# Moving the causal mask of key-major attention scores from GpSimd selects after the exponential to TensorE matmuls ahead of it

## The chip, the cores and the metric

One core of one Trainium2 chip runs the whole program. Times are microseconds of device time unless marked ns. The kernel before takes 647.46 (median of 3 runs, 642.65 to 654.04).

## The reference, cut to what matters

```python
x = L0_attn_x                                  # (8, 512, 128)
xn = layernorm(x)
# attention: 16 heads of 8, causal
q, k, v = rope(xn @ Wq + bq), rope(xn @ Wk + bk), xn @ Wv + bv
scores = where(causal, finfo.min, q @ k.T / sqrt(8))
attn = softmax(scores) @ v @ Wo + bo
# experts: top 2 of 8, 128 -> 512 -> 128
ffn = sum over the two chosen experts of share * (gelu(xn @ w1[e] + b1[e]) @ w2[e] + b2[e])
out = x + attn + ffn
```

## The kernel before, in words

Attention goes over 8 batches of 512 tokens, and in each over NI = 4 groups i of G = 4 heads. The scores of a group are computed twice. Query-major scores ("S", into the PSUM banks `wk`, two slots) are made one batch ahead and serve only for the row maxima: TensorE multiplies (L1147), adds the causal mask by a bf16 matmul of an identity with `maskb` into the same bank (L1157), and VectorE reduces (L860, L858 in `maxima`). Key-major scores ("T", into the ring of three PSUM banks `st`) come from L1136, with the row maxima already inside the contraction; ScalarE takes their exponential into `probs` (L713), and `weigh` (L1173) multiplies them with the values in the group after.

A group has six pairs (`PAIRS`). Pair `at` handles two heads, h = 0 and 1, and one of three chunks of keys (`CHUNKS[at % 3]`): key tile 0 against 512 queries, key tile 1 against 384, or key tiles 2 and 3 against 256 and 128. Only the first 128 queries of a key tile hold entries above the diagonal. For these GpSimd zeroes the exponentials above the diagonal with `affine_select`: one instruction for a pair of chunk 0 or 1 (L617), two for one of chunk 2 (L622), 8 to a group and 256 in all. `weigh` waits on their count, `masked` (L1163).

The order of each engine is written out by hand. TensorE, in `step` of its block, L1277 to L1298: for each pair the scores of T (this batch) and S (the next batch) in turns, on different quarters of the array's rows; then in pairs 0 to 2 `weigh` for the group before; in pairs 3 and 4 of groups 0 and 1 the projections of q and k for the batch after next (L1193); `turn_attn` in group 2 (L1209), `project_out` in group 3 (L1216), the transposes of the outputs before pair 5 (L1183), `project_v` before pair 5 of group 3 (L1200). In pair 1 TensorE first turns the negated maxima of the group before (L1120) and for that waits on `nm_done` (L1119). A pair's T matmuls wait until ScalarE has emptied the ring (L1114). `st_full` is counted at each head's last T matmul (L1140), that is ahead of the S matmuls of the same pair's last piece and of the S masks.

ScalarE, L716 to L740: six `exps`, each two exponentials; after pair 2 the copy of the weighed sums (L686); after pairs 3 and 4 the projections of q and k (`evac_qk`, L652).

VectorE, L1065 to L1087: six `maxima`; after the one of pair 5 it closes the group with two small operations on `nm` (L864 and L865, which count `nm_done`), and from batch 4 on adds four expert results to `acc` (`add_expert`, L1062). In pair 1 it copies the turned maxima (L874, L876), in pair 2 of groups 1 and 2 it splits q or k in two parts (L828, L830).

GpSimd, L606 to L636, works through one group at a time: the eight selects; in groups 0 and 1 the rotation of q or k of the batch after next (`rope_qk`, L545, L546, L548), which waits only for ScalarE's L652; then five indirect scatters of the routing (L596, groups 0 to 12) or, from batch 4 on, four indirect gathers (L603), each of which waits until VectorE has added the result four places back.

SyncE's queue issues, in order, the stores and loads of the row maxima (`put_mrows`, L436 and L443), the stacking of q and k (`stack`, L431, which waits for `split`), and around the experts the loads and stores of expert blocks (L465, L490). The experts (72 blocks of 128 tokens) run between batches 3 and 4; their loop touches no mask.

Of the kernel before, what the change touches and what calls it, by code (L numbers as in the profile page):

```python
# [12 lines left out]
BF16 = mybir.dt.bfloat16  # L28
# [7 lines left out]
P = 128  # L36
# [27 lines left out]

# [9 lines left out]

def routing_tables():

# [4 lines left out]

def pair_at(at):


    return divmod(PAIRS - 1 - at, 3)


class Batch:

# [11 lines left out]

def slots_of(n):


# [18 lines left out]

def ring_of(n):

# [11 lines left out]

# [5 lines left out]

# [9 lines left out]

def _s(i):
    return [("S", i, p) for p in range(PAIRS)]

# [9 lines left out]

# [11 lines left out]


def block_kernel(nc, x, wqkv, qkb, vb, wo, ob, rope, gw, w1, w2, b2, route, out):
    ctx = ExitStack()
    with ctx:
# [42 lines left out]


# [39 lines left out]

# [57 lines left out]
        masked = sem("masked")  # L328
# [60 lines left out]

# [118 lines left out]
        def _(pool):  # L508
# [6 lines left out]
            def root(b):  # L515
# [10 lines left out]
                                    compare_op=ALU.is_ge, fill=NEG, base=0, channel_multiplier=1).then_inc(pool_consts_set, 1)  # L526
            pool.wait_ge(ident_ready, 1)
# [43 lines left out]

# [34 lines left out]
            def step(b):  # L606
                for i in range(NI):
                    gpar = i % 2
                    period = NI * b.n + i
                    for u in range(PAIRS):  # L610
                        c, gp = u % 3, u // 3
                        pool.wait_ge(st_free, ring(("T", i, u, 1), b) + 1)
                        at = CHUNK_AT[c]
                        if c < 2:
                            v = probs[gpar][:, 2 * gp:2 * gp + 2, at:at + P]
                            pat = [[0, 2], [1, P]]
                            nc.gpsimd.affine_select(out=v, in_=v, pattern=pat, compare_op=ALU.is_ge, fill=0.0,  # L617
                                                    base=0, channel_multiplier=-1).then_inc(masked, 1)
                        else:
                            for k in range(2):  # L620
                                v = probs[gpar][:, 2 * gp:2 * gp + 2, at + 256 * k:at + 256 * k + P]
                                last = nc.gpsimd.affine_select(out=v, in_=v, pattern=[[0, 2], [1, P]],  # L622
                                                               compare_op=ALU.is_ge, fill=0.0, base=0,
                                                               channel_multiplier=-1)
                                last.then_inc(masked, 1)
# [17 lines left out]

# [139 lines left out]

# [202 lines left out]

# [33 lines left out]

# [22 lines left out]

# [51 lines left out]

        @block.tensor
        def _(pe):
# [6 lines left out]
            def scores(b, key_b, i, at, where=None, turns=None, beside=None):  # L1104

# [22 lines left out]
                for piece in range(2):  # L1130
                    if piece < len(by_k):
                        col, kt, width = by_k[piece]
                        q, k = stack_q[beside.n % 2], stack_k[beside.n % 2]
                        for h in range(2):
# [3 lines left out]
                                                    start=True, stop=True, skip_group_check=True)  # L1138
                            if piece == len(by_k) - 1:
                                last.then_inc(st_full, 1)  # L1140
# [205 lines left out]
            turn_attn(Batch(NB - 1), None, "epi")  # L1346
            project_out(Batch(NB - 1), None, "epi")


# [37 lines left out]
```

## Time and profile before

| | us |
|---|---|
| median of 3 runs (lowest, highest) | 647.46 (642.65, 654.04) |
| profiled execution, span from its first to its last instruction | 645.2 |
| up to the first key-major scores | 0 to 88.6 |
| batches 0 to 3 | 88.6 to about 288 |
| experts | about 289 to 443 |
| batches 4 to 7 and the end | 443.5 to 645.2 |
| busy: PE, DVE, ACT, POOL | 523.8, 442.3, 327.1, 309.9 |
| mean granted clock of PE | 0.885 |

The profiled execution's own time is not among the numbers given; only its span is. PE is TensorE's matmuls, DVE is VectorE, ACT ScalarE, POOL GpSimd, and SPq the queue of SyncE. A line L1136 is line 1136 of the kernel before.

### The profile page before, as it was taken

To read this page: it belongs to the slowest core of one execution; us is meant where nothing else is said; L and a number is where in the kernel's file an instruction comes from. 1 tells how busy PE (TensorE), PEld (TensorE's weight loads), DVE (VectorE), ACT (ScalarE), POOL (GpSimd) and SP (SyncE) were. 2 spreads that over 40 slices of the span, in tenths; PEclk is the share of its full clock that TensorE was granted. 3 is DMA by queue.
4 is the path that set the end of the run, shared out by engine and by line. 5 is a ranking of instruction groups with operands and counts; after the bars stand their busy time and mean duration, and the time that the engine had idled before them with its cause. 6 is when DMAs were issued, how large, how long until landed. Compare 5 with 4: busy or idle time off the path is not lost.

```text
span 645.2 us, 13013 instructions
## 1 busy us (share of the span) xinstructions
PE 523.8 (81%) x4132; PEld 310.1 (48%) x4132; DVE 442.3 (69%) x863; ACT 327.1 (51%) x829; POOL 309.9 (48%) x475
## 2 busy tenths in 40 slices
PE   2658679699779879875999999999878778888893
PEld 1323223233334333335999999995334334334342
DVE  7988886658747667862566666665798888886221
ACT  1301026447536546643666666666645555656640
POOL 5392146968867878820000000001775775766842
PEclk9858558879979889987999999999979989999757
DMA  7184400231231142463222222220013104201105
GB/s 207 34 233 147 112 5 15 59 101 42 59 91 50 37 111 59 164 216 98 58 67 69 65 66 68 65 66 24 18 47 102 41 21 103 68 24 35 33 17 146
DMA packets 57793, 49.10 MB, mean 76 GB/s; under 512 B 8464, under 2 KB 46864, under 8 KB 57616
## 3 DMA queue, kind: packets, MB, share of 16 engines
q1 hardware_dynamic: 50272, 34.10, 19.4%
q0 software_dynamic: 4096, 8.40, 4.6%
q10 hardware_dynamic: 3376, 5.97, 2.7%
q8 instruction: 27, 0.44, 0.3%
q14 instruction: 22, 0.18, 0.1%
HBM read 17.51 MB, written 16.25 MB: 52 GB/s over the span
## 4 chain that ended last, share of the span: by engine, by line
PE 42%; DVE 20%; POOL 18%; issue 8%; DMA 4%; ACT 3%; SPq 3%; DVEq 1%; POOLq 0%; ACTq 0%
PE st L1310 10%; POOL xg_dram L596 7%; DVE nm L860 6%; PE po L1173 6%; PE st L1136 6%; PE po L1319 5%; PE wk L1157 4%; PE st L1319 4%; DVE acc L1062 3%; POOL probs L622 3%; POOL probs L617 2%; DVE part L860 2%; SPq L431 2%; DMA m_dram<-mrow 2%; PE st L1193 2%
## 5 line engine op out<-in xcount | busy, mean ns | idle before, releaser
L713 ACT ACTIVATE probs<-st 128x384 f32<-128x384 f32 (+1 forms) x384 | 180.9, 524 | 157.8 <-PE st L1136 152.2
L617 POOL TENSOR_SCALAR_AFFINE_SELECT probs<-probs 128x256 f32<-128x256 f32 x128 | 51.7, 421 | 188.5 <-ACT probs L713 188.2
L1136 PE MATMUL st<-stack 32*128 32x512 f32 (+3 forms) x512 | 100.2, 426 | 38.8 <-ACT probs L713 19.2
L860 DVE TENSOR_REDUCE nm<-wk 128x2 f32<-128x1024 f32 (+1 forms) x97 | 108.1, 1130 | 18.4 <-PE wk L1157 17.9
L1147 PE MATMUL wk<-stack 32*128 32x512 f32 (+3 forms) x512 | 98.5, 423 | 20.4 <-DVE nm L860 14.9
L1173 PE MATMUL po<-probs,v 128*32 128x512 f32 (+3 forms) x1024 | 100.7, 494 | 13.5 <-POOL probs L617 13.3
L753 ACT ACTIVATE scratch<-st,scratch 128x128 f32<-128x128 f32 x288 | 82.1, 368 | 48.2 <-PE st L1310 47.0
L1136 PEld LDWEIGHTS st<-stack 32*128 32x128 f32 x512 | 48.2, 199 | 112.9 <-issue 55.4
L1157 PE MATMUL wk<-maskb,identb 128*128 128x256 bf16 (+1 forms) x384 | 92.0, 326 | 0.0
L1310 PE MATMUL st<-scratch 128*128 128x128 f32 x576 | 82.0, 287 | 2.2 <-DVE scratch L1024 1.6
L1310 PEld LDWEIGHTS st<-scratch 128*128 128x128 f32 x576 | 72.5, 198 | 5.6 <-DVE scratch L1024 4.1
L622 POOL TENSOR_SCALAR_AFFINE_SELECT probs<-probs 128x256 f32<-128x256 f32 x128 | 49.7, 410 | 50.0 <-ACT probs L713 50.0
L860 DVE TENSOR_REDUCE part<-wk 128x6 f32<-128x768 f32 x64 | 61.2, 957 | 17.4 <-PE wk L1157 12.2
L596 POOL DMA_INDIRECT xg_dram<-xn_room,place x64 | 63.4, 991 | 17.6 <-issue 17.3
L603 POOL DMA_INDIRECT yg<-y_dram,place x64 | 61.3, 958 | 20.8 <-issue 13.0
L1147 PEld LDWEIGHTS wk<-stack 32*128 32x128 f32 x512 | 47.5, 203 | 31.3 <-DVE nm L860 18.7
L858 DVE TENSOR_REDUCE nm<-wk 128x2 f32<-128x768 f32 x31 | 29.6, 954 | 29.8 <-PE wk L1157 29.8
L1024 DVE COPY scratch<-xn_room 128x516 f32 x72 | 30.8, 429 | 28.0 <-issue 28.0
L1173 PEld LDWEIGHTS po<-probs,v 128*32 128x32 f32 x1024 | 25.1, 116 | 48.1 <-issue 18.8
L1028 DVE COPY w_e<-probs 128x640 f32 x72 | 35.5, 494 | 11.7 <-DMA probs<-in_b_dram 1.8
L1157 PEld LDWEIGHTS wk<-maskb,identb 128*128 128x128 bf16 x384 | 22.5, 100 | 40.3 <-issue 33.1
L1062 DVE SCALAR_TENSOR_TENSOR acc<-yg,share,acc 128x128 f32<-128x128 f32 x64 | 33.5, 524 | 11.5 <-DMA yg<-y_dram,place 5.2
(113 smaller groups left out, 676.0 us busy)
## 6 DMA issues: line engine op xcount, KB each, us to landing
stack<-halves SPq DMA_DIRECT2D x64, 128.0 KB
xg_dram<-probs SPq DMA_DIRECT2D x12, 384.0 KB, 4.7
xg<-xg_dram SPq DMA_DIRECT2D x72, 64.0 KB, 1.8
y_dram<-scratch SPq DMA_DIRECT2D x72, 64.0 KB, 1.6
stack<-halves SPq DMA_DIRECT2D x64, 64.0 KB
xn_room<-in_w_dram ACTq DMA_DIRECT2D x1, 2064.0 KB, 8.8
acc<-in_x_dram SPq DMA_DIRECT2D x8, 256.0 KB, 6.0
stack<-zeros SPq DMA_DIRECT2D x32, 64.0 KB
```

The source lines that it names most:

```text
L596: nc.gpsimd.indirect_dma_start(xg_dram[:, :], bass.IndirectOffsetOnAxis(place[:, c, t:t + 1], 0), xn[:, t, :], None).then_inc(tokens_scatt ...
L603: nc.gpsimd.indirect_dma_start(yg[:, n % YB, :], None, y_dram[:, :], bass.IndirectOffsetOnAxis(place[:, c, t:t + 1], 0)).then_inc(results_ ...
L617: nc.gpsimd.affine_select(out=v, in_=v, pattern=pat, compare_op=ALU.is_ge, fill=0.0, base=0, channel_multiplier=-1).then_inc(masked, 1)
L622: last = nc.gpsimd.affine_select(out=v, in_=v, pattern=[[0, 2], [1, P]], compare_op=ALU.is_ge, fill=0.0, base=0, channel_multiplier=-1)
L713: nc.scalar.activation(probs[i % 2][:, 2 * gp + h, at:at + w], st[:, n % ST_BANKS, 0:w], ACT.Exp, scale=SCALE).then_inc(st_free, 1)
L753: last = nc.scalar.activation(h[k.p][:, c, :], h_ps[k.p][:, c * P:c * P + P], ACT.Gelu, bias=w1_e[k.p][:, F + c:F + c + 1])
L860: nc.vector.tensor_reduce(dst, src, AX.X, ALU.max, negate=True).then_inc(wk_free[w], 1)
L1136: last = nc.tensor.matmul(st[:, (n + h) % ST_BANKS, col:col + width], k[r, i, kt * P:kt * P + P], q[r, i, kt * P:S], start=True, stop=True ...
L1147: nc.tensor.matmul(out, q[r, i, j * P:j * P + P], k[r, i, 0:width], start=piece == 0, stop=False, skip_group_check=True)
L1157: last = nc.tensor.matmul(diag, identb[:, :], mask, start=False, stop=True, skip_group_check=True)
L1173: last = nc.tensor.matmul(po[32 * g:32 * g + 32, kt * P:S], v32[b.n % 2][:, kt, 4 * i + g, :], probs[i % 2][:, g, o:o + w], start=kt == 0, ...
L1310: last = nc.tensor.matmul(h_ps[k.p][:, c * P:c * P + P], w1_e[k.p][:, c * P:c * P + P], xgT[k.p][:, :], start=True, stop=True)
```

## The change

TensorE adds a mask to the T scores before the exponential. A new tile `maskt` (128 by 2 by 128, bf16) holds -1e38 below its diagonal in key-major order and 0 elsewhere; GpSimd makes it in the prologue with a memset and a select. In each pair, after the pieces of T and S and ahead of the S masks, one bf16 matmul per head of the identity with `maskt` goes into the pair's T bank, 128 columns wide for chunks 0 and 1 and 256 for chunk 2. `st_full` is counted at these matmuls. GpSimd's eight selects of a group and its waits for the exponentials are gone, with the counter `masked`; `weigh` waits on `st_free` instead, that is on ScalarE's exponentials themselves.

```diff
+            nc.gpsimd.memset(maskt[:, :, :], 0.0).then_inc(maskt_set, 1)
+            pool.wait_ge(maskt_set, 1)
+            nc.gpsimd.affine_select(out=maskt[:, :, :], in_=maskt[:, :, :], pattern=[[0, 2], [1, P]],
+                                    compare_op=ALU.is_ge, fill=NEG, base=0, channel_multiplier=-1).then_inc(maskt_set, 1)
...
             def step(b):
                 for i in range(NI):
-                    gpar = i % 2
                     period = NI * b.n + i
-                    for u in range(PAIRS):
-                        c, gp = u % 3, u // 3
-                        pool.wait_ge(st_free, ring(("T", i, u, 1), b) + 1)
-                        at = CHUNK_AT[c]
-                        if c < 2:
-                            v = probs[gpar][:, 2 * gp:2 * gp + 2, at:at + P]
-                            pat = [[0, 2], [1, P]]
-                            nc.gpsimd.affine_select(out=v, in_=v, pattern=pat, compare_op=ALU.is_ge, fill=0.0,
-                                                    base=0, channel_multiplier=-1).then_inc(masked, 1)
-                        else:
-                            for k in range(2):
-                                v = probs[gpar][:, 2 * gp:2 * gp + 2, at + 256 * k:at + 256 * k + P]
-                                last = nc.gpsimd.affine_select(out=v, in_=v, pattern=[[0, 2], [1, P]],
-                                                               compare_op=ALU.is_ge, fill=0.0, base=0,
-                                                               channel_multiplier=-1)
-                                last.then_inc(masked, 1)
                     if i < 2 and b.n + 2 < NB:
                         rope_qk(b.plus(2), i)
...
                                                     k[r, i, kt * P:kt * P + P], q[r, i, kt * P:S],
-                                                    start=True, stop=True, skip_group_check=True)
-                            if piece == len(by_k) - 1:
-                                last.then_inc(st_full, 1)
+                                                    start=piece == 0, stop=False, skip_group_check=True)
...
+                if by_k:
+                    for h in range(2):
+                        room = st[:, (n + h) % ST_BANKS, :]
+                        if at % 3 < 2:
+                            diag, mask = room[:, 0:P], maskt[:, 0, :]
+                        else:
+                            diag, mask = room.rearrange("p (a t) -> p a t", a=2)[:, :, 0:P], maskt[:, :, :]
+                        nc.tensor.matmul(diag, identb[:, :], mask, start=False, stop=True,
+                                         skip_group_check=True).then_inc(st_full, 1)
                 if by_q:
...
             def weigh(b, i, tiles):
-                pe.wait_ge(masked, b.at(8 * (NI * b.n + i) + (5 if tiles[-1] == 0 else 6 if tiles[-1] == 1 else 8), 8 * NI))
+                pe.wait_ge(st_free, ring(("T", i, 3 + min(tiles[-1], 2), 1), b) + 1)
```

## Rows read from the trace of the kernel before

**Rows 1.** The page: busy us of each engine, share of the span, instructions.
```profile
PE 523.8 (81%) x4132; PEld 310.1 (48%) x4132; DVE 442.3 (69%) x863; ACT 327.1 (51%) x829; POOL 309.9 (48%) x475
```

**Rows 2.** The page: the chain that ended last, by engine.
```profile
PE 42%; DVE 20%; POOL 18%; issue 8%; DMA 4%; ACT 3%; SPq 3%; DVEq 1%; POOLq 0%; ACTq 0%
```

**Rows 3.** Timeline of PE, batches 0 to 3: start, length, what, idle before.
```profile
112.89 0.50 PE L1136 MATMUL st<-stack 32*128 32x512 f32 x2 [0.45 <-ACT probs L713]
...
119.75 0.50 PE L1136 MATMUL st<-stack 32*128 32x512 f32 x2
...
152.94 0.50 PE L1136 MATMUL st<-stack 32*128 32x512 f32 x2 [0.45 <-ACT probs L713]
...
153.38 0.50 PE L1157 MATMUL wk<-maskb,identb 128*128 128x384 bf16 x2
153.81 1.07 PE L1173 MATMUL po<-probs,v 128*32 128x512 f32 x8
...
154.70 0.38 PE L1120 MATMUL wk<-ident,nm 128*16 128x128 f32 x2
...
158.03 0.49 PE L1136 MATMUL st<-stack 32*128 32x512 f32 x2
...
175.53 0.49 PE L1136 MATMUL st<-stack 32*128 32x512 f32 x2 [0.42 <-ACT probs L713]
...
179.25 1.93 PE L1173 MATMUL po<-probs,v 128*32 128x512 f32 x8 [2.79 <-POOL probs L617]
...
186.28 0.49 PE L1136 MATMUL st<-stack 32*128 32x512 f32 x2
...
263.00 0.49 PE L1136 MATMUL st<-stack 32*128 32x512 f32 x2 [0.45 <-ACT probs L713]
...
268.85 0.50 PE L1136 MATMUL st<-stack 32*128 32x512 f32 x2
```

**Rows 4.** Timeline of ACT, around the start of group 1 of batch 1.
```profile
151.40 0.69 ACT L652 ACTIVATE scratch<-st,qkb_sb 128x512 f32<-128x512 f32 x1 [0.58 <-PE st L1193]
152.20 0.87 ACT L713 ACTIVATE probs<-st 128x384 f32<-128x384 f32 x2
```

**Rows 5.** Timeline of POOL, the first rotation after that.
```profile
153.87 1.28 POOL L545 TENSOR_TENSOR scratch<-scratch,rope_sb 128x512 f32<-128x512 f32 x1
```

**Rows 6.** Timeline of DVE: small operations on nm, and the additions of expert results.
```profile
47.53 1.17 DVE L864 COPY nm<-part 128x4 f32<-128x4 f32 x1
48.62 1.31 DVE L865 TENSOR_TENSOR nm<-part 128x4 f32<-128x4 f32 x1
...
153.52 0.41 DVE L864 COPY nm<-part 128x4 f32<-128x4 f32 x1
...
505.72 4.46 DVE L1062 SCALAR_TENSOR_TENSOR acc<-yg,share,acc 128x128 f32<-128x128 f32 x4
...
534.81 1.71 DVE L1062 SCALAR_TENSOR_TENSOR acc<-yg,share,acc 128x128 f32<-128x128 f32 x4
```

**Rows 7.** Timeline of PE in batches 4 and 5: the longest waits for VectorE.
```profile
473.61 0.47 PE L1136 MATMUL st<-stack 32*128 32x128 f32 x2 [4.09 <-DVE nm L860]
...
526.42 0.33 PE L1136 MATMUL st<-stack 32*128 32x128 f32 x2 [3.10 <-DVE nm L860]
```

**Rows 8.** Timeline of PE in batch 7: groups 1, 2 and 3.
```profile
595.98 0.50 PE L1136 MATMUL st<-stack 32*128 32x512 f32 x2 [0.67 <-ACT probs L713]
...
603.41 0.50 PE L1136 MATMUL st<-stack 32*128 32x512 f32 x2 [0.67 <-ACT probs L713]
...
604.71 1.22 PE L1173 MATMUL po<-probs,v 128*32 128x512 f32 x8 [0.80 <-POOL probs L617]
...
615.53 0.80 PE L1136 MATMUL st<-stack 32*128 32x512 f32 x2 [0.67 <-ACT probs L713]
```

**Rows 9.** Timeline of SyncE's queue in batch 3: start, length, what.
```profile
271.02 2.52 SPq L431 DMA_DIRECT2D stack<-halves  x4
```

**Rows 10.** The chain of waits ahead of the experts, its last transfer: start, length.
```profile
301.20 2.15 DMA xg<-xg_dram
```

More of the change, by code:

```diff
@@ L228, in block_kernel @@
         maskb = sb("maskb", [P, 5, P], BF16)
+        maskt = sb("maskt", [P, 2, P], BF16)
         w1_sb = xn_room
@@ L327, in block_kernel @@
         st_free = sem("st_free")
-        masked = sem("masked")
+        maskt_set = sem("maskt_set")
         pv_done = sem("pv_done")
@@ L1247, in _ @@
             pe.wait_ge(pool_consts_set, 5)
+            pe.wait_ge(maskt_set, 2)
             first_scores(0)
```

## The prediction

> **What bounds the kernel now.** I read the page first. TensorE is busy for 81% of the span, VectorE for 69%, GpSimd for 48% [rows 1], and the chain that ended last lies 42% on TensorE, 20% on VectorE and 18% on GpSimd [rows 2]. The reader is to see two things: nothing but TensorE is near its limit, so that work added to it counts almost in full, and GpSimd, with half of its time free, is nevertheless in the chain. The timelines say why. In batches 0 to 3 GpSimd runs the scatters of one group ahead of the selects of the next, and `weigh` comes to wait for a select: TensorE stands still for 2.79 in group 3 of batch 1 [rows 3]. An undisturbed stretch from pair 0 to pair 3 takes 158.03 - 152.94 = 5.09. The one with that wait takes 186.28 - 175.53 = 10.75, since the matmuls behind the wait run at half the granted clock (a `weigh` of eight takes 1.93 where it took 1.07) [rows 3]. Seven stretches of groups 2 and 3 in batches 0 to 3 are lengthened, the first 119.75 - 112.89 = 6.86, the last 268.85 - 263.00 = 5.85 [rows 3]; the seven together are 22.4 longer than seven times 5.09. In batches 4 and 5 the long waits are for VectorE, three of them, the first 4.09, the last 3.10 and the one between as long as that [rows 7]. VectorE is then late because its four additions take 4.46 while GpSimd rotates, and 1.71 while it doesn't [rows 6].
>
> **The change part by part.** All is summed against the span, 645.2.
>
> *The new matmuls.* There are 384: 256 of 128 columns and 128 of 256. The two S masks of a pair, 768 columns together, hold TensorE from 153.38 to 153.81, 0.43 [rows 3]. At 2.4 GHz 768 columns stream in 0.32, so 0.11 is paid once for the run of masks. The new ones join that run: 2 x 0.053 for a pair of chunk 0 or 1 and 2 x 0.107 for chunk 2, 0.85 for a group. No row shows a bf16 matmul of 128 columns; the bounds are 0.053 (streaming alone; less is excluded, the columns must pass) and 0.11 (if each paid what the run now pays once). I take 0.053, because the two masks of 384 follow each other without a gap, and keep 0.11 for the range; over the groups it would add 12.
>
> What lies on the path of the 0.85: in groups 0 and 1 pair 4 already waits about 0.2 for ScalarE's copy of the projections, which hides its 0.11, leaving 0.75. In group 2 VectorE has the split to do and sets the pace from pair 1 to pair 5, so only pairs 0, 1 and 5 count, 0.43. Group 3 pays 0.85. Batches 0 to 2: 3 x 2.78 = 8.3. Batch 3: 0.75 + 0.75 + 0.43 = 1.9 and no more, since from group 2 on the experts' start hangs on SyncE's queue: it begins stacking at 271.02, when the split is done, and the block that TensorE then waits for is fetched from 301.20 to 303.35 [rows 9, 10], while TensorE is out of attention work by about 288. Batches 4 and 5: VectorE's additions hold up pair 2 in most groups and hide pairs 0 and 1, 4.0 for the eight groups. Batch 6: 2.3. Batch 7 has no S masks to join. A pair there pays 0.06 more for the change from scores to mask, and in its three uncovered hand-overs (pair 3 to 4, 4 to 5, 5 to 0) the next pair waits for an exponential that now starts a mask later, 0.1 to 0.25: 1.1 a group, 4.5 in all. Sum: 8.3 + 1.9 + 4.0 + 2.3 + 4.5 = 21.0.
>
> A rule that speaks against this: the trace has masks of 384 columns with no gap between them [rows 3]. The Trainium skill, in "TensorE: Matmul & The Clock Gate", section "Back-to-back issue gap", puts a sustained stream of weight load and matmul pairs of 128 columns at about 81 ns each. No run here shows that yet; by it the 256 narrow matmuls would cost 28 ns more each, an estimated 6 of exposed time, and the forecast below would be about 649.
>
> *The later hand-over to ScalarE.* `st_full` now comes after the S matmuls and the mask. T and S matmuls run side by side (both start at 152.94 and the masks at 153.38 [rows 3]), so only the mask's own time is added; it is in the sums above. ScalarE has the room: 0.87 for two exponentials of 384 [rows 4].
>
> *The selects go.* The 22.4 of the seven stretches end, and so does the wait of 0.80 in batch 7 [rows 8]: -23.2. What is late next there is again TensorE itself.
>
> *GpSimd's rotation moves forward.* It waited behind the selects of its group and started at 153.87 [rows 5]. Now only the copy of the projections holds it, which runs from 151.40 for 0.69 [rows 4]; so it will start at about 152.16 and run 1.28 three times, to 156.0. VectorE's L864 and L865 fall into that time: L864 started at 153.52 [rows 6] and will be ready about 0.2 later. In the prologue, with GpSimd's additions running back to back, these two took 1.17 and 1.31 instead of some 0.4 and 0.2 [rows 6]: each waited for the end of one GpSimd operation. So L864 ends with the second rotation operation (about 154.8) and L865 with the third (156.2). TensorE needs both: the turning of the maxima, at 154.70 before [rows 3], would be due at 155.0 and comes at 156.2. That is a new wait of 1.2, with T and S of pair 1 and everything behind it in TensorE's queue. It can happen where a rotation was just issued: groups 1 and 2 of batches 0 to 3 and group 1 of batch 4, nine; in group 1 of batch 0 the half clock shifts the two apart. 8 x 1.2 = 9.6. Bounds: 0, if L864 slips in after the first rotation operation (it misses that gap by 0.3), and 1.9 each, the whole delay of VectorE.
>
> *The additions in batches 4 and 5.* The three waits of 4.09, 3.10 and 3.10 shrink, because the rotation ends 1.8 earlier, but L864 and L865 come first and the additions after: a wait of 1.2 at pair 1 and about 1.0 at pair 2 stay. 10.3 - 3 x 2.2 = 3.7 gained.
>
> *The clock in batch 7.* Group 1 takes 603.41 - 595.98 = 7.43, group 2, after the wait of 0.80, takes 615.53 - 603.41 = 12.1 [rows 8], the matmuls behind the wait at half clock, and group 3 as long. The hand-over waits of about 0.7 were there in group 1 too and the clock held. Without the 0.80 I take it to hold for groups 2 and 3: 12.1 - 7.4 - 0.8 - 0.4 (for group 2's own transposes) = 3.5, and 4.3 in group 3: -7.8. Bounds 0 and -7.8.
>
> *At nothing:* the memset and select for `maskt`, about 0.8 of GpSimd in the prologue, lie ahead of an rstd that VectorE takes up only 2 later; without that cover they cost 0.8. Scatters and gathers start earlier and none is waited for.
>
> Sum: 645.2 + 21.0 - 23.2 + 9.6 - 3.7 - 7.8 = 641.1. The median is 2.3 above the span of the profiled execution, whose own time isn't shown; I carry that over: 643. That is 0.7% less than 647.46.
>
> **The rivals.** *A, faster: the rotation passes between VectorE's operations.* For it: the gap is missed by only 0.3 of 1.28. Against it: the new masks push L864 further into the second operation. The 9.6 go, and about 1.2 in each of the three addition groups: 643 - 13.2 = 630.
>
> *B, slower: the clock falls in the new waits.* In groups 1 and 2 of batches 0 to 4 TensorE waits 0.45 for ScalarE at pair 0 [rows 3] and then 1.2 at the turning, twice in each batch. A fall cost 10.75 - 5.09 - 2.79 = 2.9 beside its wait in batch 1 [rows 3]. In eight groups that is 23, and batch 7 then keeps its half clock, 7.8: 643 + 31 = 674; it decides from about five falls (643 + 15). Against it: in batches 0 to 3 TensorE waited 1.7 elsewhere with the clock held.
>
> *C, no gain: each new matmul pays 0.11.* 643 + 12 = 655. For it: no row has one so narrow; against it: the masks of 384 stream without a gap.
>
> **How the numbers follow.** My forecast, 643, has 0.5; C 0.17, A 0.2, B 0.13. The range for 8 in 10 reaches to A at 629 and past C to 662, where part of batch 7's clock gain is lost as well. The median can be told from no change at about 2%, 634.5 to 660.4. Faster by more: A, 0.2. Slower by more: B and an edge of C, 0.15. Within: 0.65.
>
> **What would show it.** The new matmuls start 0.05 apart, and TensorE's busy time grows by 20 to 28. No wait of L1173 for GpSimd is left. The rotation starts within 0.1 of the end of L652, and the next L864 and L865 take over 0.8 each. L1120 waits about 1.2 in eight or nine groups. Group 2 of batch 7 takes about 8. The forecast is wrong if L864 stays short (then A), if the granted clock is low in groups 1 and 2 (B), or if the masks start 0.1 apart (C).

## The result, and the profile after

The kernel after takes 626.51 (median of 4 runs, 624.0 to 634.07), the kernel before beside it 645.06 (median of 4, 641.49 to 654.04). The ratio is 0.9681, with a 95% interval of 0.9607 to 0.9755: 3.2% faster, by more than can be mistaken for no change. (Medians here hold every run; ratios leave out disturbed runs of both kernels, so the two can differ.) The forecast was 643.0 with a range of 629 to 662. It was wrong. In size the nearest rival is A, at 630, and the measured time lies 3.5 below that too.

Lines have moved: L1073 is the T matmul (L1136 before), L1082 S (L1147), L1091 the new mask, L1100 the S mask (L1157), L1115 `weigh` (L1173), L1057 the turning of the maxima (L1120), L808 and L809 the two small operations on `nm` (L864, L865), L1003 the additions (L1062), L509, L510 and L512 the rotation (L545, L546, L548).

The page of the kernel after: busy time of each engine, and the chain that ended last, by engine.

```profile
PE 526.3 (84%) x4516; PEld 328.4 (53%) x4516; DVE 434.0 (69%) x863; ACT 328.1 (53%) x829; POOL 211.6 (34%) x221
...
PE 63%; DVE 18%; ACT 5%; issue 5%; DMA 4%; SPq 2%; DVEq 1%; POOL 1%; POOLq 0%; ACTq 0%
```

Beside [rows 1, 2]: TensorE has 384 instructions more, but its busy time grew by 2.5 only. GpSimd fell from 18% of the chain to 1%, and TensorE rose from 42% to 63%.

Where the time went is read from windows of both kernels. First the kernel before: batches 0 to 3 (from group 1 of batch 0 to the start of group 3 of batch 3), batches 4 to 6, batch 7 to the end. The columns are the window, its length, busy time and instructions of each engine, the granted clock of TensorE, the share of the DMA engines, GB/s.

```profile
102.34:274.33 171.99, 144.07 (x1229) 61.53 (x1230) 119.83 (x190) 96.66 (x200) 135.37 (x200) 0.92 0.25 74
443.52:588.28 144.76, 119.25 (x1061) 53.48 (x1062) 122.37 (x196) 81.82 (x168) 94.51 (x150) 0.95 0.19 50
...
588.28:645.20 56.92, 40.96 (x270) 19.39 (x270) 15.74 (x41) 26.77 (x56) 32.17 (x54) 0.71 0.23 61
```

The same windows of the kernel after:

```profile
102.92:260.77 157.85, 144.86 (x1396) 71.42 (x1397) 121.62 (x190) 97.19 (x200) 91.95 (x88) 1.00 0.28 81
430.23:572.36 142.13, 122.98 (x1204) 61.72 (x1205) 114.32 (x196) 82.26 (x168) 57.67 (x56) 1.00 0.19 51
...
572.36:624.60 52.24, 38.00 (x318) 18.27 (x318) 13.75 (x41) 26.81 (x56) 19.18 (x20) 0.89 0.24 67
```

The first window is 14.1 shorter, the second 2.6, the third 4.7; with +0.9 in the prologue and around the experts that makes the 20.6 between the two spans (645.2 and 624.6). In the first window TensorE ran 167 more instructions and was busy only 0.8 longer, as the granted clock rose from 0.92 to 1.00: at full clock the masks fit into what the waits for the selects, and the half clock behind them, had taken.

The timeline of the kernel after around the start of group 2 of batch 1, all engines, shows the place of the prediction's largest error:

```profile
157.87 1.26 POOL L509 TENSOR_TENSOR scratch<-scratch,rope_sb 128x512 f32<-128x512 f32 x1 [1.27 <-ACT scratch L597]
...
158.85 0.49 PE L1073 MATMUL st<-stack 32*128 32x512 f32 x2 [0.46 <-ACT probs L658]
...
159.09 1.27 POOL L510 TENSOR_TENSOR scratch<-scratch,rope_sb 128x512 f32<-128x512 f32 x1
...
159.29 0.28 PE L1091 MATMUL st<-maskt,identb 128*128 128x128 bf16 x2
...
159.41 0.49 PE L1100 MATMUL wk<-maskb,identb 128*128 128x384 bf16 x2
159.43 0.96 DVE L808 COPY nm<-part 128x4 f32<-128x4 f32 x1
...
159.83 1.06 PE L1115 MATMUL po<-probs,v 128*32 128x512 f32 x8
...
160.30 0.15 DVE L809 TENSOR_TENSOR nm<-part 128x4 f32<-128x4 f32 x1
160.38 1.22 DVE L804 TENSOR_REDUCE nm<-wk 128x2 f32<-128x1024 f32 x1
160.44 1.27 POOL L512 TENSOR_TENSOR scratch<-scratch 128x512 f32<-128x512 f32 x1
...
160.71 0.38 PE L1057 MATMUL wk<-ident,nm 128*16 128x128 f32 x2
```

L808 waits for the end of the rotation's second operation, as forecast, here and in the six other groups of batches 0 to 3 behind a rotation (0.96 in all seven). L809 does not wait for the third: it runs in 0.15 and ends at 160.45, 0.26 before the turning L1057 starts, which has waited for nothing. Grouped over the whole kernel, the turnings waited 1.0 in 64 instructions, and in batches 0 to 3 L809 took 157 ns as a mean of 14:

```profile
L1057 PE MATMUL wk<-ident,nm 128*16 128x128 f32 x64 | 12.9, 286 | 1.0 <-ACT probs L658 0.7 <-ACTq L722 0.3
```

```profile
L808 DVE COPY nm<-part 128x4 f32<-128x4 f32 x14 | 7.9, 566 | 0.5
L809 DVE TENSOR_TENSOR nm<-part 128x4 f32<-128x4 f32 x14 | 2.2, 157 | 0.0
```

Then the additions of batches 4 and 5 and the waits of TensorE for the maxima behind them, against 4.46 for four and waits of 4.09, 3.10 and again 3.10 before [rows 6, 7]. VectorE:

```profile
455.39 2.53 DVE L1003 SCALAR_TENSOR_TENSOR acc<-yg,share,acc 128x128 f32<-128x128 f32 x4
467.09 1.71 DVE L1003 SCALAR_TENSOR_TENSOR acc<-yg,share,acc 128x128 f32<-128x128 f32 x4
...
491.81 2.52 DVE L1003 SCALAR_TENSOR_TENSOR acc<-yg,share,acc 128x128 f32<-128x128 f32 x4
```

TensorE:

```profile
459.20 0.33 PE L1073 MATMUL st<-stack 32*128 32x128 f32 x2 [1.51 <-DVE nm L804]
...
495.62 0.33 PE L1073 MATMUL st<-stack 32*128 32x128 f32 x2 [1.49 <-DVE nm L804]
...
508.50 0.33 PE L1073 MATMUL st<-stack 32*128 32x128 f32 x2 [1.49 <-DVE nm L804]
```

### The profile page after: what moved, and what is told of

Read it like the earlier page. It is cut to its first block, busy times and chain, and to the rows that moved or that the text cites. A ratio compares the mean times of both kernels' runs of the same rounds, so it can differ in the third digit from the quotient of the medians.

```text
span 624.6 us, 13527 instructions
## 1 busy us (share of the span) xinstructions
PE 526.3 (84%) x4516; PEld 328.4 (53%) x4516; DVE 434.0 (69%) x863; ACT 328.1 (53%) x829; POOL 211.6 (34%) x221
## 4 chain that ended last, share of the span: by engine, by line
PE 63%; DVE 18%; ACT 5%; issue 5%; DMA 4%; SPq 2%; DVEq 1%; POOL 1%; POOLq 0%; ACTq 0%
PE po L1115 11%; PE st L1073 10%; PE st L1253 10%; PE st L1091 7%; DVE nm L804 6%; PE wk L1100 6%; PE po L1262 5%; PE st L1262 4%; PE st L1135 4%; ACT probs L658 3%; PE wk L1082 2%; DMA m_dram<-mrow 2%; DVE part L804 1%; SPq L391 1%; DVE xn_room L751 1%
## 5 line engine op out<-in xcount | busy, mean ns | idle before, releaser
L1073 PE MATMUL st<-stack 32*128 32x512 f32 (+3 forms) x512 | 93.3, 399 | 31.2 <-ACT probs L658 19.0
L1082 PE MATMUL wk<-stack 32*128 32x512 f32 (+3 forms) x512 | 95.5, 411 | 20.1 <-DVE nm L804 14.8
L509 POOL TENSOR_TENSOR scratch<-scratch,rope_sb 128x512 f32<-128x512 f32 x14 | 17.7, 1264 | 252.5 <-ACT scratch L597 252.4
L1073 PEld LDWEIGHTS st<-stack 32*128 32x128 f32 x512 | 44.8, 185 | 97.4 <-ACT probs L658 54.1
L1115 PE MATMUL po<-probs,v 128*32 128x512 f32 (+3 forms) x1024 | 89.5, 446 | 0.0
L1100 PE MATMUL wk<-maskb,identb 128*128 128x256 bf16 (+1 forms) x384 | 87.1, 311 | 0.0
L1082 PEld LDWEIGHTS wk<-stack 32*128 32x128 f32 x512 | 46.0, 197 | 31.5 <-DVE nm L804 18.7
L1091 PE MATMUL st<-maskt,identb 128*128 128x128 bf16 (+1 forms) x384 | 62.4, 245 | 0.0
L1091 PEld LDWEIGHTS st<-maskt,identb 128*128 128x128 bf16 x384 | 21.9, 97 | 36.4 <-issue 28.7
L1262 PE MATMUL st<-w_e,scratch 128*128 128x128 f32 x288 | 39.0, 279 | 0.4 <-ACT scratch L698 0.4
L1115 PEld LDWEIGHTS po<-probs,v 128*32 128x32 f32 x1024 | 23.7, 109 | 28.4 <-issue 22.2
L1262 PE MATMUL po<-w_e,scratch 128*128 128x128 f32 x288 | 38.1, 275 | 0.4 <-issue 0.4
```

Source lines behind the costliest of these rows:

```text
L1073: last = nc.tensor.matmul(st[:, (n + h) % ST_BANKS, col:col + width], k[r, i, kt * P:kt * P + P], q[r, i, kt * P:S], start=piece == 0, sto ...
L1082: nc.tensor.matmul(out, q[r, i, j * P:j * P + P], k[r, i, 0:width], start=piece == 0, stop=False, skip_group_check=True)
L1091: nc.tensor.matmul(diag, identb[:, :], mask, start=False, stop=True, skip_group_check=True).then_inc(st_full, 1)
L1100: last = nc.tensor.matmul(diag, identb[:, :], mask, start=False, stop=True, skip_group_check=True)
L1115: last = nc.tensor.matmul(po[32 * g:32 * g + 32, kt * P:S], v32[b.n % 2][:, kt, 4 * i + g, :], probs[i % 2][:, g, o:o + w], start=kt == 0, ...
L1262: last = nc.tensor.matmul(y_ps[k.p][:, 0:D], h[k.p][:, c, :], w2_e[k.p][:, c * D:c * D + D], start=c == 0, stop=c == FC - 1)
```

## The experiments

A "stretch" is the time from the T scores of pair 0 to those of pair 3, a "group" that from pair 0 to the pair 0 of the next. The kernel after has, in batches 1 and 2, groups of 11.32, 11.32, 10.51 and 12.56. Ratios are to the kernel before on the same chip.

**The masks left out, and twice.** The first kernel drops L1084 to L1092 and ends each pair with its own T matmul, so that keys above the diagonal stay unmasked. The second adds:

```diff
+                        nc.tensor.matmul(diag, identb[:, :], mask, start=False, stop=False, skip_group_check=True)
                         nc.tensor.matmul(diag, identb[:, :], mask, start=False, stop=True,
```

> The kernel after without the 384 mask matmuls on the key-major scores; st_full is counted at each head's last T matmul, as before the change. The key-major scores stay unmasked, so the attention is not causal in the weighing. Theory (the gain of the change is the end of the selects' lateness, and the new matmuls cost what they stream, about 0.8 a group): a group of batches 1 and 2 takes 10.55 instead of 11.32, the median falls by about 20 to 606. Rival (the new matmuls fill waits of TensorE and cost almost nothing): within 3 of 626.5.

> The kernel after with every mask matmul on the key-major scores issued twice (the second adds -1e38 once more, which changes no exponential). Theory (each costs its streaming, 0.053 for 128 columns and 0.107 for 256, exposed but for pair 4): 0.8 more a group, 12.1 instead of 11.3, about 22 more in all, 649. Rival (a fixed price of 0.11 for each matmul of 128 columns with its own weight load): 1.3 or more a group, about 660. Rival (they fill waits): under 632.

Without masks 615.19 (610.12 to 616.43), ratio 0.9518 [0.9426, 0.961]; with masks twice 641.84 (639.26 to 650.82), ratio 0.9929 [0.9888, 0.997]. In the profiles (spans 612.8 and 641.7) the plain group is 10.55 without masks, 11.32 with one set and 11.98 with two: 0.77 for the first, 0.66 for the second. The first window is 149.7 long without masks and 157.85 with them, so that masks cost 8.2 there; batches 4 to 6 take 136.6 and 142.1, 5.5. Against the kernel before, the one without masks gains 22.3 in batches 0 to 3 and 8.1 in batches 4 to 6. In batch 7 it gains 0.4 only, and takes 4.3 more than the kernel with masks: the clock fell there (shown below). That is most of why its median missed the 606 expected of it. With masks twice it came out 7 below the 649 expected: beside the kernel after, the three windows grew by 9.5, 6.3 and 1.2; in the last of them, batch 7, the clock stayed up. The timeline of the kernel with masks twice shows what a narrow mask costs:

```profile
165.15 0.23 PE L1091 MATMUL st<-maskt,identb 128*128 128x128 bf16 x1
165.21 0.22 PE L1092 MATMUL st<-maskt,identb 128*128 128x128 bf16 x1
165.27 0.22 PE L1091 MATMUL st<-maskt,identb 128*128 128x128 bf16 x1
165.32 0.22 PE L1092 MATMUL st<-maskt,identb 128*128 128x128 bf16 x1
165.38 0.49 PE L1101 MATMUL wk<-maskb,identb 128*128 128x384 bf16 x2
```

Four of 128 columns take 165.38 - 165.15 = 0.23, 0.058 each. That is 0.005 above the streaming alone, and rival C (0.11 each) is out. The Trainium skill, "TensorE: Matmul & The Clock Gate", section "Back-to-back issue gap", has about 81 ns for a sustained pair of weight load and 128-column matmul and about 56 for an isolated one; this run of four with one stationary operand has 58, so the trace is with the second figure and not with the rule that spoke against the change.

**The gap filled, and a longer rotation.** L512, the sum, waits for the two products, so a short gap stands between L510 and L512, through which L809 might have slipped. One kernel puts a spare multiplication into that gap, the other puts it after the rotation:

```diff
                 nc.gpsimd.tensor_tensor(a_, a_, rope_sb[:, 0], ALU.mult).then_inc(rope_products, 1)
                 nc.gpsimd.tensor_tensor(b_, b_, rope_sb[:, 1], ALU.mult).then_inc(rope_products, 1)
+                nc.gpsimd.tensor_tensor(spare[:, k], rope_sb[:, 0], rope_sb[:, 1], ALU.mult)
                 pool.wait_ge(rope_products, b.at(4 * b.n + 2 * k + 2, 4))
                 nc.gpsimd.tensor_tensor(qk[:, k], a_, b_, ALU.add).then_inc(roped, 1)
```

> The kernel after with one more GpSimd multiplication of 128x512 between the second and third operation of each rotation, issued without a wait, into a spare tile. Theory (VectorE's second small operation on nm slips through the gap between the second and third rotation operation, which is there because the third waits for the products): the gap now has an operation in it, L809 takes about 1.3 instead of 0.15, the turning of the maxima waits about 1 in groups 1 and 2 of batches 0 to 5, and the median rises by 8 to 14, to 634 to 640. Rival (two small operations pass together whenever the first gets through): L809 stays at 0.15 and the time within 3 of 626.5.

> The kernel after with the same additional multiplication, but behind the third operation of each rotation: GpSimd is busy as long as with the gap filled, and the gap between the second and third stays. Theory: L809 stays short and the time within 3 of 626.5. Rival (what hurts is GpSimd being busy longer beside VectorE, not the gap): as slow as with the gap filled.

They took 642.03 (635.02 to 652.13), ratio 1.0 [0.994, 1.0059], and 644.26 (634.6 to 647.21), ratio 0.9938 [0.9855, 1.002]: both about as long as the kernel before, but mainly for another reason than the theory of the gap gave. The timeline of the kernel with the gap filled, GpSimd and VectorE at the start of group 2 of batch 1:

```profile
162.14 1.27 POOL L511 TENSOR_TENSOR scratch<-scratch,rope_sb 128x512 f32<-128x512 f32 x1
162.48 0.96 DVE L810 COPY nm<-part 128x4 f32<-128x4 f32 x1
163.35 0.15 DVE L811 TENSOR_TENSOR nm<-part 128x4 f32<-128x4 f32 x1
163.37 1.28 POOL L512 TENSOR_TENSOR spare<-rope_sb 128x512 f32<-128x512 f32 x1
```

L810 and L811 are L808 and L809 here. The next GpSimd operation starts 0.02 after L811 has started, and it still takes 0.15. The groups of batches 1 to 3 keep their 11.3 and 10.5. So no gap is needed in these, and the second small operation stayed short (0.30 at most) in every group of the batches: the theory, that it slips through a gap, falls.

Group 2 of batch 0 of the same kernel, at 13.40 in place of 10.51, shows the other side:

```profile
114.98 3.98 DVE L810 COPY nm<-part 128x4 f32<-128x4 f32 x1
...
117.68 1.25 POOL L514 TENSOR_TENSOR scratch<-scratch 128x512 f32<-128x512 f32 x1
...
119.18 0.38 PE L1059 MATMUL wk<-ident,nm 128*16 128x128 f32 x2 [2.73 <-DVE nm L811]
```

Here the first small operation, the copy, became ready under the rotation's first operation. It waited to 118.96, where the last of the rotation ends (118.93), and the turning waited 2.73 with it. With the spare operation last the copy of the same group took 2.21, to the gap ahead of the sum, and the turning waited 0.95. So a stall of the kind forecast does exist, by the first small operation and not by the second; in the kernel after the copy always became ready under the second operation, and the stall did not come.

What grew in batches 4 and 5 is the four additions, from 2.53 to 3.56, with their stretches from 7.1 to between 8.1 and 9.5:

```profile
493.58 3.56 DVE L1005 SCALAR_TENSOR_TENSOR acc<-yg,share,acc 128x128 f32<-128x128 f32 x4
```

With the spare operation last they take 3.36, and those stretches 8.3 to 9.3. Batches 4 to 6 are 6.7 longer than in the kernel after with the gap filled and 7.6 with the spare operation last; batch 7 is 1.5 and 4.9 longer. The profile with the gap filled is of its shortest run (635.02), so part of what its median lost is not seen. One more GpSimd operation costs where the additions meet it, once where the copy met it, and beyond that by the clock.

**Rotation held back, rotation cut.** The first sends the rotation to about where it stood before; the second multiplies 128 of 512 columns, leaves the rest unrotated, and so shortens it:

```diff
+                        pool.wait_ge(st_free, ring(("T", i + 1, 0, 0), b) + 1)
                         rope_qk(b.plus(2), i)
```

```diff
-                nc.gpsimd.tensor_tensor(a_, a_, rope_sb[:, 0], ALU.mult).then_inc(rope_products, 1)
+                nc.gpsimd.tensor_tensor(a_[:, :P], a_[:, :P], rope_sb[:, 0, :P], ALU.mult).then_inc(rope_products, 1)
```

> The kernel after, with GpSimd's rotation held back until ScalarE has done the first exponential of the next group, about where it stood behind the selects. Theory of the prediction (the rotation moved forward costs 1.2 in each of eight groups): groups 1 and 2 of batches 0 to 3 get 1.2 shorter, about 8 to 10 in all. Rival (the two small operations on the maxima pass together and nothing waits for them; only the four additions of batches 4 and 5 suffer from a rotation): groups of batches 0 to 3 stay within 0.2 at 11.3 and 10.5, and batches 4 and 5 lose 4 to 10, since the rotation now ends about 2 later and meets more of the additions (longer than the 2.53 for four of the kernel after); the time is 4 to 12 above the kernel after.

> The kernel after, with the two multiplications of each rotation on 128 of their 512 columns (the rest of the columns stays unrotated), so that a rotation takes about 2.0 instead of 3.8. Theory (a rotation costs only where the additions of batches 4 and 5 meet it): batches 0 to 3 stay as they are; in groups 2 of batch 4 and 1 and 2 of batch 5 the stretch from pair 0 to pair 3 falls from 7.1 to about 6.3 or less, L1003 from 2.53 to at most 2.0 for four, and the time is 3 to 5 less than that of the kernel after. Rival (the long stretches there come from the number of VectorE's operations in the group, not from the port that it shares with GpSimd): they stay at 7.1 and the time is within 1. Second rival (the prediction's own step, the rotation holds up the maxima of groups 1 and 2): batches 0 to 3 gain too, 5 to 9 in all.

Held back: 632.31 (627.59 to 637.6), ratio 0.9755 [0.9683, 0.9826]. This is the direct test of the step that failed. The timeline of VectorE and GpSimd at the start of group 2 of batch 1 shows the first small operation at 0.17, free of the rotation:

```profile
159.41 0.17 DVE L809 COPY nm<-part 128x4 f32<-128x4 f32 x1
...
160.28 1.27 POOL L509 TENSOR_TENSOR scratch<-scratch,rope_sb 128x512 f32<-128x512 f32 x1 [1.25 <-ACT probs L659]
```

Yet the groups of batches 1 and 2 are those of the kernel after to 0.02, and the first window takes 158.1 against 157.85. So the forecast's eight stalls do not exist in the kernel after, and neither does a smaller form of them. The additions (3.42 in group 2 of batch 4) and the stretches of batch 5 (7.8 and 8.5) got worse, as the rival said, but cost only 2.5 in batches 4 to 6; the larger loss in the profile, 8.0, is in batch 7, where the clock fell.

Cut: 620.44 (617.06 to 629.98), ratio 0.9629 [0.9549, 0.9709], with every set of additions at 1.71 and the three stretches at 6.0 in place of 7.1; batches 0 to 3 unchanged. Batches 4 to 6 take 138.7 in place of 142.1, 3.4 less, which is what the rotation's meeting with the additions still costs the kernel after. Of the rest of the gain in the profile (617.06 against 626.42) 3.9 lie ahead of group 1 of batch 0, where the first rotations are cut too.

**Only GpSimd's queue eased, selects kept.** The kernel before with the scatters in another order:

```diff
-                        for n in range(SCATTERS * period, min(SCATTERS * (period + 1), 2 * NT)):
+                        first = 20 * b.n + (0, 3, 6, 13)[i]
+                        for n in range(first, min(first + (3, 3, 7, 7)[i], 2 * NT)):
```

> The kernel before, with the selects kept and only GpSimd's queue eased: the 20 scatters of a batch stand 3, 3, 7 and 7 in its four groups instead of 5 each, so that those ahead of the selects of groups 1, 2 and 3 are fewer where they were late. Theory (the selects cost through their lateness alone, some 20 in batches 0 to 3): most of the stretches of 6.8 to 11.3 from pair 0 to pair 3 in these batches become 5.1, and the time falls by 12 to 20 from the kernel before, to about 630. Rival (the lateness is due to the selects' own time or to the rotation, not to the scatters ahead of them): the long stretches stay and the time is within 4 of the kernel before. Second rival (the lateness moves to groups 0 and 1 of the next batch, behind the seven scatters): the long stretches move there and the time is as before or up to 10 slower.

It took 641.66 (630.03 to 646.08), the kernel before beside it 645.45 (640.16 to 656.06): too near to call a gain. The profile splits that. Up to group 2 of batch 3 all stretches are 5.1 to 7.2, and it is 16.0 ahead of the kernel before (144.64 against 160.66). Then ScalarE, whose load of the experts' weights goes over the tile that the last scatters read, stands still with the exponentials behind it:

```profile
256.11 1.09 ACT L714 ACTIVATE probs<-st 128x512 f32<-128x512 f32 x2 [8.53 <-DMA xg_dram<-xn_room,place]
```

I had moved the last scatter one group later. This kernel also has two stalls of the copy, in group 2 of batch 0 (the turning waits 1.89) and in group 2 of batch 4:

```profile
455.75 4.21 DVE L865 COPY nm<-part 128x4 f32<-128x4 f32 x1
...
460.01 1.41 POOL L548 TENSOR_TENSOR scratch<-scratch 128x512 f32<-128x512 f32 x1
...
460.18 0.38 PE L1121 MATMUL wk<-ident,nm 128*16 128x128 f32 x2 [2.65 <-DVE nm L866]
```

The copy became ready under the selects, with the rotation right behind them, and got through at 459.96, in the gap ahead of the sum (L548).

Next the scatters stand 4, 3, 6 and 7, so that the last four are where they were:

> The kernel before with the scatters spread 4, 3, 6 and 7 over the groups of a batch, the last four now in group 0 of batch 3, so that ScalarE's load of the experts' weights is not held behind them as it was with 3, 3, 7 and 7. Theory (the lateness of the selects in batches 0 to 3 came from GpSimd's queue): these batches take 15 to 19 less than in the kernel before, the rest stays, and the time is 15 to 20 below the kernel before, near the kernel after. Rival (the gain is lost again at the experts' start or to the clock in batches 4 to 7): batches 0 to 3 gain, and the time is less than 8 below the kernel before.

634.25 (631.4 to 637.81) against 645.83 beside it: medians 11.6 apart, though the ratio, 0.9956 [0.9895, 1.0016], does not tell it from no change. In the profile batches 0 to 3 take 160.1 instead of 171.99, not the 15 to 19 less that was expected: group 2 still waits 1.29 for a select, and a fallen clock behind it makes stretches of 9.28 and 7.97. Easing the queue takes away a little over half of the lateness here (11.9 of 22.3), and three quarters with 3, 3, 7 and 7 up to group 2 of batch 3 (16.0 of 21.2, the whole being what the kernel without masks gains there); it leaves waits at which the clock falls.

**Selects where GpSimd is free.** Can the two be had together? First the kernel after with selects in batches 6 and 7; then selects in batches 0 to 3 (scatters spread) and 6, masks in 4, 5 and 7, with the kernel after beside it:

```diff
+SELECTS = (0, 1, 2, 3, 6)
...
+                    for u in range(PAIRS if b.n in SELECTS else 0):
...
+                if by_k and beside.n not in SELECTS:
```

> The kernel after in batches 0 to 5; in batches 6 and 7, where GpSimd has no scatters and few other duties, the selects on the exponentials are back and TensorE adds no causal mask. Theory (a mask costs TensorE 0.45 a group in batch 6 and about 1.2 in batch 7, and the selects are late only behind scatters or gathers): batch 6 has groups of about 10.0, batch 7 of 7.5, and the time is 5 to 7 less than that of the kernel after, if the clock holds. Rival (TensorE's idle time in batch 7 grows as the masks leave it, and the granted clock falls): batch 7 has groups of 11 to 12 after the first two, as in the kernel before, and the time is that of the kernel after or up to 5 above it.

> The kernel after in batches 4, 5 and 7 (masks on TensorE). In batches 0 to 3 and 6 the selects on GpSimd are back, and the scatters of a batch stand 4, 3, 6 and 7 in its groups, with the last four in group 0 of batch 3, where they stood before. Theory (selects that are in time cost nothing, masks cost 0.8 a group, and the clock in batch 7 holds better with the masks): batches 0 to 2 take 44.6 each instead of 45.7, batch 6 has groups of 10.0 instead of 10.4, and the time is 4 to 7 less than that of the kernel after beside it. Rival (the waits for selects, short as they are, let the clock fall or come back in batch 3 or 6): single stretches from pair 0 to pair 3 of over 6.5 are seen there, and the time is within 3 of the kernel after or above it.

> The kernel after, unchanged, as the measure for the two others on the same chip. Theory: batches 0 to 6 take the same times as in the profile shown, to 0.3, and only batch 7 differs, by up to 8, with the clock. Rival: the batches with waits (4 and 5) differ as well.

Selects in batches 6 and 7: 632.68 (629.11 to 640.56), ratio 0.9798 [0.9718, 0.9878]. Batch 6 has its groups of 10.0, as expected; batch 7 takes 58.6 to the end in place of 52.2, as the rival had it. Selects in 0 to 3 and 6: 636.03 (625.11 to 643.73), ratio 0.9885 [0.9759, 1.0011]; the kernel after beside them 626.97 (624.05 to 637.11), ratio 0.982 [0.9767, 0.9873]. The latter repeats the profile of the kernel after in the first two windows (157.83 and 142.13) and differs in batch 7 alone (53.7). By the profiles the mixed kernel is ahead by 1.4 as batch 7 begins (568.23 against 569.60) and loses 10.7 in it, although the two run the same program from there on, but for the last selects of batch 6. Windows of batch 7, the first three groups, of the mixed kernel:

```profile
568.23:577.12 8.89, 7.47 (x67) 3.38 (x68) 3.97 (x13) 6.23 (x14) 4.60 (x6) 1.00 0.11 33
577.12:588.55 11.43, 10.20 (x65) 3.77 (x65) 1.95 (x7) 6.21 (x14) 3.84 (x4) 0.67 0.09 24
588.55:602.68 14.13, 13.09 (x69) 5.52 (x69) 2.15 (x7) 6.85 (x15) 4.11 (x5) 0.50 0.07 19
```

and of the kernel after beside it:

```profile
569.60:578.49 8.89, 7.47 (x66) 3.37 (x67) 3.73 (x13) 6.22 (x14) 3.84 (x4) 1.00 0.13 35
578.49:588.42 9.93, 8.65 (x65) 3.37 (x65) 1.96 (x7) 6.23 (x14) 3.85 (x4) 0.83 0.10 28
588.42:598.79 10.37, 9.18 (x69) 3.79 (x70) 1.80 (x7) 6.71 (x15) 3.87 (x4) 0.84 0.09 26
```

Group 0 is alike to 0.01; in group 1 the clock falls, once to stay low (0.50 in group 2 is 1.2 GHz) and once for a part of the time. The kernel without masks, where TensorE is busy for 6.08 in group 0, shows it as well:

```profile
556.27:563.94 7.67, 6.08 (x56) 2.73 (x56) 3.62 (x12) 6.10 (x14) 3.83 (x4) 1.00 0.15 38
563.94:575.24 11.30, 9.94 (x53) 3.77 (x53) 2.08 (x8) 6.25 (x14) 3.84 (x4) 0.51 0.09 25
```

And so does the kernel before with the scatters 4, 3, 6 and 7. Its batch 7 is the program of the kernel before, whose group 1 took 7.43 at full clock; here group 1 takes 10.23, with TensorE waiting for ScalarE as before and for no select:

```profile
585.44:595.67 10.23, 8.82 (x52) 3.19 (x53) 3.33 (x7) 6.15 (x14) 7.77 (x15) 0.67 0.09 26
```

**The mixed kernel with the masks of batch 7 twice** asks whether TensorE's own work holds the clock.

```diff
+                        if beside.n == NB - 1:
+                            nc.tensor.matmul(diag, identb[:, :], mask, start=False, stop=False, skip_group_check=True)
```

> The kernel of the selects where GpSimd is free, with the masks of batch 7 added twice (a mask of -1e30 twice is a mask still), so that TensorE is busy for some 8.2 of 9.5 in a group there instead of 7.5 of 8.9. Theory (the clock fell in batch 7 since TensorE stood idle for too large a part of it, and the masks fill that part): groups of 9.5, 9.1 and 9.5 and 25.3 to the end, 53.4 in all, with the clock at full height; batch 7 begins at about 568 as before it, and the time is 622 to 624, 2 to 5 below that of the kernel after. Rival (the clock falls in batch 7 for another reason, such as what came in batches 4 to 6): groups of 11 to 14 stay in batch 7, and the time is 630 to 640.

(The mask is -1e38, twice it is finite.) 625.53 (624.57 to 632.24), ratio 0.9718 [0.9662, 0.9773]. Batch 7 began 2.5 later than expected (570.55), and the 622 to 624 were missed by that; but the batch is as expected, to 0.04 in each of its first three groups and to 0.12 from there to the end. The three are at full clock:

```profile
570.55:580.09 9.54, 8.34 (x78) 4.21 (x79) 4.02 (x13) 6.26 (x14) 4.65 (x7) 1.00 0.11 31
580.09:589.22 9.13, 8.07 (x76) 3.99 (x77) 1.96 (x7) 6.26 (x14) 3.86 (x5) 1.00 0.11 31
589.22:598.72 9.50, 8.47 (x80) 4.43 (x81) 1.89 (x7) 6.75 (x15) 3.82 (x4) 1.00 0.11 30
```

With more work batch 7 was shorter: 53.35 to the end, against 64.4 in the mixed kernel. Each figure is of one profile, but the times say the same: five of its six runs lie between 624.57 and 627.61, where the mixed kernel's are spread from 625.11 to 643.73. In the whole it is level with the kernel after (626.51 and 626.97 in its two series), so no version that computes the whole result clearly beats it.

## Why the prediction was wrong, step by step

The forecast for the span was 645.2 - 4.1 = 641.1; it was 624.6. By the three windows:

| | forecast | measured | of it: selects gone (no masks against before) | masks (after against no masks) |
|---|---|---|---|---|
| batches 0 to 3 | -3.8 | -14.1 | -22.3 | +8.2 |
| batches 4 to 6 | +3.8 | -2.6 | -8.1 | +5.5 |
| batch 7 and end | -4.1 | -4.7 | -0.4 | -4.3 |

*The step that failed* is "GpSimd's rotation moves forward", +9.6: "So L864 ends with the second rotation operation (about 154.8) and L865 with the third (156.2)." The first half holds (L808 takes 0.96), the second does not: L809 runs in 0.15, and the turning waits for nothing. With the rotation held back, the groups concerned do not change by 0.02, so the term is 0. It rested on one pair of rows in the prologue, 1.17 and 1.31 [rows 6]: I took "each waited for the end of one GpSimd operation" as a rule, where no row showed these two under a rotation. The bound of 0 was in the text, but only for a first operation that slips in after the rotation's first; where the first small operation did become ready that early, it waited past that point each time (3.98, 2.21, and 1.44 in the kernel without masks). Why the second waited for a whole operation in the prologue and in no batch remains open; the gap ahead of the sum is not the reason, since it passed without one. Why the first passed the end of one operation in some places and not in others is open as well. Rival A was near in size and half right in its reason: the first small operation did not slip in early, the second did.

The term makes 9.6 of the 16.5 between forecast and measured span. Without it the sum gives 631.5, still 6.9 too long: 4.4 from the waits and the clock in batches 4 to 6, 2.8 from the masks there and in the first window, 0.6 from batch 7, less the 0.9 of the prologue and the experts.

*The additions* were mis-sized, and so was what follows them: the three waits, 10.3 in all, were to shrink to 6.6, and measured 4.5 (1.51, 1.49 and 1.49). The additions meet one operation of the rotation instead of most of it, 2.53 for four instead of 4.46. The stall of 1.2 in batch 4 was not there either, and as the waits got short the granted clock of batches 4 to 6 went from 0.95 to 1.00; this I had counted nowhere. Without masks it is -8.1 together, where I had -3.7 and the stall of 1.2, -2.5.

*The masks* were nearly right outside batch 7: 0.77 for a plain group (0.75 in the sum), 8.2 in batches 0 to 3 (10.2, which counts group 0 of batch 0 too), 5.5 in 4 to 6 (6.3). Groups 1 and 2 pay 0.56 and 0.26 where I had 0.75 and 0.43.

*The selects' lateness*, 22.4 in the seven stretches, was right: 22.3. That GpSimd's queue made half of it or more is shown by the scatters moved, with the selects kept: 16.0 of 21.2 by group 2 of batch 3 in one order, 11.9 of 22.3 in the other.

*Batch 7*: -4.1 was forecast and -4.7 came, partly for the reason given. The clock held for most of the batch (0.89 in place of 0.71), but the wait of 0.80 was not what decided: without masks that wait was gone as well, and the clock fell; and in the kernel before with its scatters moved it was down in group 1 already, ahead of any such wait. That the masks' own work helps to keep it up, where I had entered 4.5 of cost alone, is what the kernels with masks twice speak for; it is no guarantee, since the kernel with the rotation held back and the mixed one had the same masks and fell.

*The check on busy time* missed as well. TensorE's was to grow by 20 to 28 and grew by 2.5. I summed the new matmuls, which did cost 14.6 (526.3 against 511.7 without masks), and forgot that those at half clock, behind the old waits, would now be short: 12.1 less without selects (523.8 to 511.7).

Rival B, a falling clock in groups 1 and 2, did not come: the clock is 1.00 there.

## What to carry to other kernels

In this kernel a wait cost its own length and the half clock behind it, so price its removal by stretches with and without it (seven stretches gave 22.4, and 22.3 was measured); a new stall that rests on a single pair of rows from another stage should weigh little beside its bound of zero. Where small work on a second engine is late, what stands ahead of it in that queue can be moved first: that brought between half and three quarters of the gain in batches 0 to 3, but left waits at which the clock fell, which the masks on TensorE did not in these batches.

## What the runs showed of the hardware

Under a rotation's second operation (512 columns) a small copy on VectorE waited for its end (0.96 or 1.15 instead of 0.17), and the two-input operation right behind it passed with it (0.15), even where the next GpSimd operation followed at once. Where the copy became ready earlier in an unbroken run of GpSimd operations, it waited past the ends of some of them: 1.44, 2.21, 3.03 and 4.21 up to the gap ahead of the sum, 3.98 up to the rotation's end where that gap was filled. A run of four additions, each with two inputs in SBUF, took 1.71 alone, 2.53, 3.4 to 3.6 and 4.46 to 5.60 as more of the rotation lay beside it, while reductions out of PSUM kept their 1.22 (160.38, under L512). The Trainium skill, "SBUF — State Buffer", section "Who interferes with whom", has a VectorE instruction with two SBUF inputs contend with a GpSimd instruction that reads SBUF, and `tensor_reduce` never; the additions and the reductions agree with this. The trace shows besides that not every small instruction pays a wait of its own.

The clock in batch 7: the same program, with group 0 alike to 0.01, went on at 1.00 for most of the batch or fell to 0.67 and 0.50 in the next two groups, and batch 7 took 52.2 to 64.4 for it. In both kernels with its masks twice it stayed at 1.00 through the first three groups. In the kernel before it was at 1.00 in groups 0 and 1, with less work in them, and fell behind the wait of 0.80; the same batch behind other scatters was at 0.67 in group 1, without that wait. What sets the moment stays open, and with it some of the spread between runs of the kernel after (624 to 637).
